# The rows of the last expert layer's scores: broadcast from one partition of SBUF instead of from memory

### What does this kernel compute?

```python
scores = jax.nn.sigmoid((xt @ gate.T).astype(jnp.float32))
_, sel = jax.lax.top_k(scores + expert_bias[None, :], TOP_K)
top_scores = jnp.take_along_axis(scores, sel, axis=1) * ROUTE_SCALE
...
routed = (routed.astype(jnp.float32) * scores_sorted[:, None]).astype(x.dtype)
xb = routed.astype(jnp.bfloat16)
...
    h = jax.nn.silu(xb @ w1e.T) * (xb @ w3e.T)
    oe = (h @ w2e.T).astype(routed.dtype)
```

### What was edited?

The tensor score_rows in memory goes. Each row of score_rows in SBUF (one expert, one partition, 512 values) is sent to all 128 partitions by a transfer of its own that reads the row 128 times. A pair is two such transfers, so the semaphore of a pair counts 32 and not 16; ScalarE, before it writes score_rows again, waits for the pairs that read it.

```diff
-        score_dram = nc.dram_tensor("score_rows", (N_SEQ, EXPERTS, SEQ), F32).ap()
-        scores_out = sem("scores_out")
...
                     if g >= 2:
-                        e.wait_ge(scores_out, 16 * (g - 1))
+
+                        for q in range((g - 2) * EXPERTS // 2, (g - 1) * EXPERTS // 2):
+                            e.wait_ge(scores_in[q % 3], 32 * (q // 3 + 1))
                     e.activation(score_rows[g % 2], psum[0:EXPERTS, :], ACT.Copy).then_inc(free, 1)
...
-                        e.wait_ge(scores_in[n // 2 % 3], 16 * (n // 6 + 1))
+                        e.wait_ge(scores_in[n // 2 % 3], 32 * (n // 6 + 1))
...
                         wait_read(e, "rows1", g)
-                        e.dma_start(score_dram[g], score_rows[g % 2]).then_inc(scores_out, 16)
-                        e.wait_ge(scores_out, 16 * (g + 1))
                         if g == 0:
                             e.wait_ge(scattered[1], 16 * 2 * HT)
                     for pair in range(2) if kind == "rows1" else (2 + piece[2] // 2,):
                         q = g * EXPERTS // 2 + pair
                         if q >= 3:
                             e.wait_ge(scaled_done, 2 * (q - 2))
-                        e.dma_start(score_pairs[q % 3], score_dram[g, 2 * pair:2 * pair + 2, :].partition_broadcast(P)
-                                    ).then_inc(scores_in[q % 3], 16)
+                        for j in range(2):
+
+                            e.dma_start(score_pairs[q % 3][:, j, :], score_rows[g % 2][2 * pair + j:2 * pair + j + 1, :]
+                                        .unsqueeze(1).to_broadcast([1, P, SEQ])).then_inc(scores_in[q % 3], 16)
```

### What does the profiler show before the change?

One profiled execution on the slowest core, in us unless ns is written; L12 is line 12 of the kernel. 1 busy time (PEld: TensorE's weight loads), 2 busy tenths in 40 slices (PEclk: granted clock), 3 DMA queues, 4 the chain that ended last, 5 costly groups with the idle time before them and its releaser, 6 DMA issues.

```text
span 1130.6 us, 20755 instructions
## 1 busy us (share of the span) xinstructions
PE 956.6 (85%) x8005; PEld 594.8 (53%) x8012; DVE 723.2 (64%) x1511; ACT 489.2 (43%) x884; POOL 335.1 (30%) x383
## 2 busy tenths in 40 slices
PE   4899999899989999979999999967984667946764
PEld 3455555555555556556666557756653423424342
DVE  2698789768986898931324434325468677787655
ACT  2554644464536444521232214324776237772222
POOL 2717064524563345510001241263002511001010
PEclk9999999899989999979999999988997678976787
DMA  8211034502200114121000025553110120010221
GB/s 308 82 30 48 7 93 144 166 3 68 77 21 28 53 58 126 53 93 71 0 1 1 20 84 145 164 177 107 43 38 23 57 75 1 31 63 1 94 76 37
DMA packets 57920, 78.15 MB, mean 69 GB/s; under 512 B 17345, under 2 KB 41409, under 8 KB 57185
## 3 DMA queue, kind: packets, MB, share of 16 engines
q1 hardware_dynamic: 54128, 66.84, 18.2%
q0 software_dynamic: 3504, 9.97, 3.1%
q10 hardware_dynamic: 192, 0.03, 0.0%
HBM read 57.60 MB, written 18.68 MB: 67 GB/s over the span
## 4 chain that ended last, share of the span: by engine, by line
PE 48%; DVE 20%; issue 8%; POOL 8%; ACT 6%; SPq 5%; DMA 5%; DVEq 0%; POOLq 0%; ACTq 0%
PE bank L456 29%; PE bank L680 4%; PE dots_mem L623 4%; DVE area L1045 3%; POOL sorted_rows L1449 2%; SPq L1521 2%; PE bank L472 2%; PE bank L544 2%; PE dots_mem L538 2%; DVE quad_mem L1349 2%; DVE stats L1053 2%; POOL w_in L1463 2%; DVE area L1317 2%; PE bank L556 1%; SPq L1503 1%
## 5 line engine op out<-in xcount | busy, mean ns | idle before, releaser
L456 PE MATMUL bank<-hT,w_in 128*128 128x512 f32 x576 | 265.0, 604 | 12.2 <-DVE rowB L1045 8.1
L1045 DVE SCALAR_TENSOR_TENSOR area<-bank,params,area 128x511 f32<-128x511 f32 (+2 forms) x213 | 157.8, 741 | 38.1 <-ACT area L775 37.1
L456 PEld LDWEIGHTS bank<-hT,w_in 128*128 128x128 f32 x576 | 105.3, 192 | 125.7 <-issue 107.9
L1045 DVE SCALAR_TENSOR_TENSOR rowB<-bank,params,rowB 128x511 f32<-128x511 f32 (+2 forms) x192 | 142.1, 740 | 43.5 <-ACT rowB L775 43.2
L1388 POOL TENSOR_SCALAR stats<-stats 128x4 f32<-128x4 f32 x36 | 8.9, 248 | 464.2 <-DVE stats L1057 425.3
L1402 POOL TENSOR_TENSOR area<-area,consts 128x512 f32<-128x512 f32 x64 | 83.4, 1303 | 185.4 <-DMA area<-cum_rows 185.4
L680 PE MATMUL bank<-w_in,quad_mem 128*128 x368 | 93.2, 394 | 3.6 <-issue 3.1
L775 ACT ACTIVATE rowB<-bank,params 128x512 f32<-128x512 f32 x64 | 49.7, 776 | 103.1 <-PE bank L456 103.1
L456 PE MATMUL bank<-quad_mem,XN 128*128 128x512 bf16 x121 | 43.0, 494 | 52.0 <-DVE quad_mem L1349 51.5
L775 ACT ACTIVATE area<-bank,params 128x512 f32<-128x512 f32 x71 | 55.1, 776 | 63.5 <-PE bank L456 63.2
L1194 DVE TENSOR_TENSOR area<-bank,area 128x512 f32<-128x512 f32 x32 | 22.1, 691 | 93.9 <-PE bank L456 88.8
(11 more groups left out here) (216 smaller groups left out, 1729.7 us busy)
## 6 DMA issues: line engine op xcount, KB each, us to landing
area<-cum_rows SPq DMA_DIRECT2D x128, 128.0 KB, 3.0
sorted_rows<-quad_mem SPq DMA_DIRECT2D x2, 2944.0 KB, 16.0
quad_mem<-sorted_rows SPq DMA_DIRECT2D x22, 256.0 KB, 3.7
expert_rows<-quad_mem SPq DMA_DIRECT2D x22, 256.0 KB, 2.3
w_in<-in_w_in SPq DMA_DIRECT2D x9, 512.0 KB, 7.7
y_mem<-score_rows SPq DMA_DIRECT2D x6, 512.0 KB, 3.8
wide<-score_rows SPq DMA_DIRECT2D x5, 512.0 KB, 4.8
w_in<-score_rows SPq DMA_DIRECT2D x5, 512.0 KB, 4.6
```

Of the source, the lines that this page charges most:

```text
L456: ins = e.matmul(psum[:, cols], lhsT, rhs, start=(i == 0), stop=(i == len(pairs) - 1))
L1045: ins = e.scalar_tensor_tensor(out=dst[:, s:SEQ], in0=banks[b][:, 0:SEQ - s], scalar=w(TAPS - 1 - s), in1=dst[:, s:SEQ], op0=ALU.mult, op1 ...
```

### What were the times without the change?

| what | value |
|---|---|
| time, median of 3 runs | 1138.04 us (1131.86 to 1139.68) |
| profiled execution, its own time | 1132.41 us |
| its span | 1130.6 us, mean granted TensorE clock 0.925 |
| busy share of the span | PE 85%, DVE 64%, PEld 53%, ACT 43%, POOL 30% |
| queue 1 (SyncE and others) | 66.84 MB, 18.2% of 16 engines |
| chain that ended last | PE 48%, DVE 20%, issue 8%, POOL 8%, ACT 6%, SPq 5%, DMA 5% |
| second batch of the last layer | store of the scores issued at 984.10 us, last scaling (L1349) at 1044.41 us |

### Did it help?

Run time went up by 16.5%.

The changed kernel takes 1322.99 us (median of 4 runs, 1320.89 to 1324.77) against 1138.86 us before in the same comparison: ratio 1.1646, 95% interval 1.1601 to 1.169. It is slower by 16%. The profiled execution took 1323.05 us, its span is 1321.2 us.

What follows compares the result with a forecast made beforehand. The prediction held that score loading already bounds the end and one source partition slows each row to 8.7 us. Four batches, each 70 us plus 2 of latency, grow by 147 us in all, giving 1285 us, range 1150 to 1400.

Steps and rivals of the forecast that it cites:

- The path is already bound by the loads at the start of a batch: First, third and fourth batch: the chain of waits holds a 1.47 us store and the first load behind it.
- A row costs 8.7 us, an estimate of three engines' worth between bounds of 1.6 and 26: Row loads from one SBUF partition: 1.6 us if it feeds all 16 engines, 26 if one; three engines' worth taken, 8.7.
- the rule of the Trainium skill: SBUF reads: partitions 0 to 3 share one 27.2 GB/s port, so a row takes 9.6 us, the sum about 1312 us.
- The batches grow by 39, 46, 50 and 12 us, 147 in all: From store to last scaling: batches of 33, 26, 22 and (the second) 60 us grow to 70 us plus 2 of latency.
- Little hides it, because the queue loads at most three pairs ahead: Load queue: little of the batches' 147 us growth is hidden, as at most three pairs are loaded ahead.
- Without the narrow source only the stores would go, 4.4 us, for 1134 us: Rival on row loads: one partition feeds all engines at full rate, two rows land in 3.8 us; no separate chance given.

### Why was the prediction right in its direction and mechanism, and where its sizes missed?

The main cause is measured: with the change each row of 256 KB is read 128 times out of one partition of SBUF, and that takes 9.75 us, 27 GB/s for all 16 transfer engines together, where two rows (512 KB) from memory landed in 3.8 us. Eight rows make a batch 80 to 84 us long, where it was 22 to 60. VectorE waits 204 us for rows instead of 11.5, and TensorE behind it 227 us for the scaled activations instead of 52. With each row read from 16 partitions instead of one the kernel took 1140.17 us and not 1322.99; with the same rows taken from memory, 1139.91 us; with single source partitions again, but 16 apart, 1219.13 us.

- *The path is already bound by the loads at the start of a batch.* Right: VectorE's waits for the first pair of the first, third and fourth batch grew from 0.5, 5.5 and 5.5 us to 17.0, 21.9 and 21.9. After the change, though, it waits for every pair of a batch, 16 waits in all.
- *A row costs 8.7 us, an estimate of three engines' worth between bounds of 1.6 and 26.* This was the term of the sum that was mis-sized: 9.75 us. The bounds lay a factor of 16 apart and the three engines stood on no row, so that the estimate came this near is luck. That eight rows go one behind the other was put into the sum without a row too. It held because the rows lie side by side and neighbouring partitions share the narrow way out: with the rows 16 partitions apart the later pairs came every 8 to 10 us instead of 19. By the rule of the Trainium skill (SBUF — State Buffer, The DMA port swizzle), partitions 0 to 3 share a port of 27.2 GB/s, by which a row would take 9.6 us, an estimate. The trace agrees, with 26.9 GB/s, and the run with the rows 16 partitions apart agrees with the shared part of that rule.
- *The batches grow by 39, 46, 50 and 12 us, 147 in all.* They grew by 48.0, 53.7, 58.3 and 23.8 us, 183.8 in all. The same row price is behind each of the four: 8 to 12 us more for a batch of eight rows than forecast, of which 8 x 1.05 us are 8.4. Over four batches that is 34 of the 37 us by which the forecast sum fell short.
- *Little hides it, because the queue loads at most three pairs ahead.* It held, but not for that reason alone: the queue itself filled up. SyncE stood 16.6 to 19.5 us in the issue of most pairs behind the first, so not even three pairs were under way, and the stores of the result behind them landed in 14.1 us instead of 2.2.
- *Without the narrow source only the stores would go, 4.4 us, for 1134 us.* That rival lost, and its sum would not have held either: with 16 source partitions and no store the kernel took 1140.17 us, 1.0031 of before (1.0010 to 1.0053). For the first pair of the third and fourth batch VectorE waited 6.5 us there, longer than the 5.5 us for the 1.47 us store and the load of before.
- *The sum had no term for TensorE's clock.* In the waits the granted clock fell to 0.50, the lower of its two levels (1.2 GHz), and it was still there when TensorE began on the last expert's products (1300.4 to 1304.5 us). It came back only during the last 40 products: at a mean of 0.70 they took 7.64 us in the chain after, at 1.00 before 5.40 us. That is part of the 7 us outside the four batches, and small.

With half of each row sent, two half rows took 9.88 us where two whole ones took 19.53, which shows that the price is one of bytes. That kernel took 1179.69 us (one run), and at 4.9 us a row the same sum of batches gives 1180 us. So near a hit is partly luck: the sum has the batches grow by 8, 0, 15 and 19 us, and in the trace they grew by 14, -2, 15 and 20.

What stays open: how much of the 3 us that the 16 source partitions cost over the kernel before is the later first pair (three waits, 14.5 us in all against 11.5) and how much the wider write. How the rate goes with 2, 4 or 8 source partitions was not tried, and why rows 16 partitions apart start at the slow rate is not shown.

### What carries over to other kernels?

Before a row is spread over all partitions by a transfer that stays in SBUF, count the partitions that it is read from, not only the bytes that it writes: here one partition gave 27 GB/s to all 16 engines, while a stop in memory cost 1.47 us a batch and moved 225 GB/s afterwards. If the stop is to go, the source has to lie on many partitions first (16 gave 159 GB/s), and the gain is then at most the store, which here came out as none. A saved step of 1.5 us should be set against the time that the new route takes for all the bytes behind it.

### What did the runs show of the hardware that was not expected?

- The DMA share does not tell bytes: with the rows read from one partition the engines moved 26 to 30 GB/s at a share of 0.89 to 0.91; with the pairs read from memory they had moved 225 at 0.63.
- Transfers of one queue from sources 16 partitions apart do go side by side, but not from the start: the first pair took about 20 us and the next ones 8 to 10 us each, at 31 GB/s from 911.0 to 920.3 us and 54 from 920.3 to 930.0.
- A slow transfer stops the issuing engine: from the third row on, SyncE stood in the issue of a row about as long as a row took (two rows in 19.53 us, two half rows in 9.88 us).
